# A two-layer kernel (Mamba scan, top-2 experts, linear attention, top-1 experts): routing in 6 loop steps, everything behind it 11 or more steps earlier

## What was changed

Routing of a part is put on 6 steps in place of 11: several of its handovers between engines now stand in one and the same step. The scatter issues four indirect DMAs a step, in four steps. The first tile of a batch stands 8 steps behind the end of its routing (before: 14). For the four batches the tiles stand at steps 63, 95, 127 and 159 (before 74, 106, 138, 170); a batch is still two parts. Gathers, combination, attention (`ATT`) and last layer (`MOE`) follow from these; the last layer starts 19 steps behind a part's attention (before 22), and the loop has 236 steps (before 257). Tokens are loaded 3 steps ahead of their tile (before 4). `act_s` has 6 places (before 5). `xd` and `x2n` share memory with other tiles, `tokT` gets its own; `slot`, `emap` and `sel` have a place for every batch.

```diff
-    W1R, W2R, AR, BCR, UR = 4, 2 * GRP, GRP + 1, 6, 4
+    W1R, W2R, AR, BCR, UR = 4, 2 * GRP, GRP + 2, 6, 4
...
-    D_F, D_E, D_C, D_G = 18, 29, 93, 115
-    TILE0 = 14
...
+    UNITS = [(0, 1), (2, 3), (4, 5), (6, 7)]
...
+    SCAN0, D_F = 15, 18
...
+    for unit, ntl in zip(UNITS, NTL):
+        ROUTED.append(scan_at(unit[-1]) + D_F + 6)
+        first_tile = ROUTED[-1] + NT // 2 * len(unit) + 4
+        if TILE_STEP:
+            first_tile = max(first_tile, TILE_STEP[-1] + 1)
+        OUTS_STEP += [first_tile + min(m + GRP, ntl) - 1 + 2 for m in range(0, ntl, GRP)]
+        TILE_STEP += [first_tile + m for m in range(ntl)]
+        for m, b in enumerate(unit):
+            GATHER_STEP[b] = OUTS_STEP[-1] + 4 + 6 * m
+            COMBINE_STEP[b] = GATHER_STEP[b] + 5
...
+        ATT.append(max([COMBINE_STEP[b] + 1] + [at + 11 for at in ATT[-1:]]))
+    MOE = [at + 19 for at in ATT]
...
-        xd = sb("xd", [XR, H])
+        xd = xn_a[0:XR, :, :].rearrange("p t d -> p (t d)")
...
-        x2nT = tokT = sb("x2nT", [P, H])
+        x2nT = sb("x2nT", [P, H])
+        tokT = sb("tokT", [P, H])
...
+        x2n = num.rearrange("p (t d) -> p t d", d=D)
...
-                first += [(n, b) for n in {1: ("out",), 5: ("ffn.T",), 7: ("route",), 9: ("pair",)}.get(k, ())]
+                first += [(n, b) for n in {0: ("out",), 2: ("ffn.T",), 3: ("route",), 4: ("pair",)}.get(k, ())]
...
-                    if k == TOKENS_AT[g] - 4:
-                        load_tokens(i, g)
+                        if t == TOKENS_STEP[g] - 3:
+                            load_tokens(u, g)
...
-                if 0 <= k < PARTS * NT:
-                    part, tt = k // NT, k % NT
+                if not 0 <= k < len(UNITS[u]) * NT // 2:
+                    return
...
+                for tt in (2 * k % NT, 2 * k % NT + 1):
                     for c in range(2):
                         G.indirect_dma_start(
...
-                if k == 3:
+                if k == 2:
                     rstd_of("ffn", b)
-                if k == 6:
+                if k == 3:
                     S.activation(x1nT, filled(act, "ffn.T", b), ACT.Copy).then_inc(has_read("ffn.T", b), 1)
-                if k == 9:
+                if k == 5:
                     act.wait_ge(gap_ready, b + 1)
...
             def inputs(b, k):
...
-                        after_read(dve, "in.T", b - 1)
+                        dve.wait_ge(b_stored, 16 * b)
+                        after_read(dve, "in.dt1", b - 1)
...
             def route(b, k):
...
-                if k == 2:
+                if k == 1:
                     bank = filled(dve, "out", b)
...
+                if k == 2:
+                    newton("ffn", b)
...
                 if k == 4:
-                    newton("ffn", b)
...
-                if k == 8:
                     bank = filled(dve, "route", b)
...
-                if k == 10:
+                if k == 5:
                     ranks_of_pairs(b, part)
                     weights_of_tokens(b)
```

More of the change, by code:

```diff
@@ L65, in build_program @@
[L65 to L69, removed]
+    UNITS = [(0, 1), (2, 3), (4, 5), (6, 7)]
+    NU = len(UNITS)
+    UNIT_OF = {b: u for u, unit in enumerate(UNITS) for b in unit}
+    NTL = [(2 * H * len(unit) + E * (TR - 1)) // TR for unit in UNITS]
+    TILES = [range(sum(NTL[:u]), sum(NTL[:u + 1])) for u in range(NU)]
@@ L71, in scan_at @@
+    GROUPS = [[TILES[u][m:m + GRP] for m in range(0, NTL[u], GRP)] for u in range(NU)]
+    NG = [len(groups) for groups in GROUPS]
+    GROUP = [tiles for groups in GROUPS for tiles in groups]
+    UNIT_GROUPS = [range(sum(NG[:u]), sum(NG[:u + 1])) for u in range(NU)]
+    GROUP_OF = {j: g for g, tiles in enumerate(GROUP) for j in tiles}
+    MOST = max(NTL)
+    SCAN0, D_F = 15, 18
     def scan_at(b):
         return SCAN0 + N * b
-    STEPS = scan_at(NB - 1) + D_G + LAST + 1
+    ROUTED, TILE_STEP, OUTS_STEP, GATHER_STEP, COMBINE_STEP = [], [], [], {}, {}
@@ L76, in build_program @@
+    TOKENS_STEP = [TILE_STEP[tiles[0]] for tiles in GROUP]
+    LOAD_STEP = []
+    for u in range(NU):
+        for m, j in enumerate(TILES[u]):
+            at = TILE_STEP[j - W1R] + 1 if j >= W1R else 0
+            LOAD_STEP.append(max(at, ROUTED[u] + 1 + m) if m < W1R else at)
+    ATT = []
+    for b in range(NB):
+        ATT.append(max([COMBINE_STEP[b] + 1] + [at + 11 for at in ATT[-1:]]))
+    MOE = [at + 19 for at in ATT]
+    STEPS = MOE[-1] + 13
     xT_dram = nc.dram_tensor("bc_scratch", (NB, 2 * N, H), F32, kind="Internal").ap()
-    xs_dram = [nc.dram_tensor(f"token_scratch{n}", (NTL * TR, D), F32, kind="Internal").ap() for n in range(2)]
@@ L78, in build_program @@
-    ys_dram = [nc.dram_tensor(f"expert_scratch{n}", (NTL * TR, D), F32, kind="Internal").ap() for n in range(2)]
+    xs_dram = [nc.dram_tensor(f"token_scratch{n}", (MOST * TR, D), F32, kind="Internal").ap() for n in range(2)]
+    ys_dram = [nc.dram_tensor(f"expert_scratch{n}", (MOST * TR, D), F32, kind="Internal").ap() for n in range(2)]
     RESID, NUMBER, WEIGHT, ROW = D, 2 * D, 2 * D + 1, 2 * D + 2
@@ L265, in build_program @@
         sel_ready = sem("sel_ready")
-        xs_scattered = [sem(f"xs_scattered{n}") for n in range(2)]
+        xs_scattered = [sem(f"xs_scattered{u}") for u in range(NU)]
         xg_loaded = [sem(f"xg_loaded{n}") for n in range(2)]
@@ L309, in parts_at, with units_at, attention_at, moe_at @@
         def parts_at(t, begin):
[L310 to L315, removed]
+            return [(b, t - scan_at(b) - begin) for b in range(NB)]
+        def units_at(t):
+            return [(u, t - ROUTED[u]) for u in range(NU)]
+        def attention_at(t):
+            return [(b, t - ATT[b]) for b in range(NB)]
+        def moe_at(t):
+            return [(b, t - MOE[b]) for b in range(NB)]
         def side_fills(t):
@@ L323, in side_fills @@
             for b, k in parts_at(t, D_F):
-                first += [(n, b) for n in {1: ("out",), 5: ("ffn.T",), 7: ("route",), 9: ("pair",)}.get(k, ())]
[L325 to L328, removed]
+                first += [(n, b) for n in {0: ("out",), 2: ("ffn.T",), 3: ("route",), 4: ("pair",)}.get(k, ())]
+            first += [("xg", g) for g in range(len(GROUP)) if t == TOKENS_STEP[g] - 2]
+            first += [("o", g) for g in range(len(GROUP)) if t == OUTS_STEP[g]]
+            for b, k in attention_at(t):
                 first += [(n, b) for n in {3: ("attn.T",), 5: ("k", "q"), 7: ("v",), 9: ("den",), 12: ("wide",),
@@ L331, in side_fills @@
                 last += [(n, b) for n in {14: ("gate",)}.get(k, ())]
-            for b, k in parts_at(t, D_G):
+            for b, k in moe_at(t):
                 first += [(n, b) for n in {3: ("moe.T",), 5: ("logits",), 7: ("rank",)}.get(k, ())]
@@ L374, in batch_part, with wait_last_two, gathered_of @@
             return x[b // PARTS, b % PARTS * H:(b % PARTS + 1) * H].rearrange("(t p) d -> p t d", p=P)
-        def group(g):
-            return range(GRP * g, min(GRP * g + GRP, NTL))
         def wait_outputs_of(eng, j):
-            n = side_no[f"o{j % NTL // GRP}", j // NTL]
+            n = side_no["o", GROUP_OF[j]]
             eng.wait_ge(side_filled[n % 2], n // 2 + 1)
-        def wait_last_two(eng, sems, i):
-            for j in (NG * i + NG - 2, NG * i + NG - 1):
-                eng.wait_ge(sems[j % 2], j // 2 * 16 + 16)
+        def wait_last_two(eng, sems, u):
+            for g in UNIT_GROUPS[u][-2:]:
+                eng.wait_ge(sems[g % 2], g // 2 * 16 + 16)
+        def gathered_of(u):
+            return (UNITS[u][-1] + 1) * 2 * NT * 16
         @block.sync
@@ L420, in load_bc, with load_weights @@
                              .to_broadcast([P, 2, H])).then_inc(bc_loaded[m % BCR], 16)
[L422 to L425, removed]
+            def load_weights(j):
+                u = next(u for u in range(NU) if j in TILES[u])
+                m = j - TILES[u][0]
+                if m == 0:
+                    sp.wait_ge(emap_ready, u + 1)
                 if j >= W1R:
@@ L447, in store_outputs @@
[L447 to L456, removed]
@@ L458, in experts, with load_tokens @@
-            def experts(i, k):
-                for g in range(NG):
-                    if k == TOKENS_AT[g] - 4:
-                        load_tokens(i, g)
[L462 to L467, removed]
+            def load_tokens(u, g):
+                if g == UNIT_GROUPS[u][0]:
+                    sp.wait_ge(xs_scattered[u], len(UNITS[u]) * 2 * NT * 16)
+                if g >= 2:
+                    n = side_no["xg", g - 2]
+                    sp.wait_ge(side_filled[n % 2], n // 2 + 1)
+                n, at = len(GROUP[g]), (GROUP[g][0] - TILES[u][0]) * TR
+                sp.dma_start(xg[:, g % 2, 0:n, :], xs_dram[u % 2][at:at + n * TR].rearrange("(j p) d -> p j d", p=TR))\
+                    .then_inc(xg_loaded[g % 2], 16)
@@ new lines, in store_outputs @@
+            def store_outputs(u, g):
+                after_read(sp, "o", g)
```

(158 more changed lines are left out.)

105 lines of the change are left out of this document (43 added, 62 removed).

## The program it belongs to

```python
# x: (4, 1024, 128) float32; T = 4096 tokens in all
x = x + mamba(layernorm(x))           # conv 4 taps, 16 states: h = a_t*h + b_t*u_t, scanned along 1024
x = x + experts(layernorm(x))         # 8 experts, two a token
x = x + linear_attention(layernorm(x))
x = x + switch(layernorm(x))          # 8 experts, one a token, capacity 2.0
def experts(x):
    w, sel = top_k(x @ router_w, 2); w = softmax(w)
    for e in range(8):
        a, g = split(x @ W1[e] + b1[e])          # 128 -> 2 x 336
        out += weight_of(e) * ((a * silu(g)) @ W2[e] + b2[e])
```

## The kernel as it stood

| | before |
|---|---|
| median of 3 runs | 1178.59 us (1176.33 to 1179.28) |
| the profiled execution's own time | 1176.34 us |
| its span | 1174.3 us |
| TensorE busy | 852.1 us (73%) |
| VectorE busy | 797.0 us (68%) |
| GpSimd busy | 710.9 us (61%) |
| ScalarE busy | 637.1 us (54%), of it 224.5 us in 175 table loads |
| granted TensorE clock, mean | 0.846 of full speed |

### Profiler output for the unedited kernel

How to read it: one execution, slowest core, us unless ns; L and a number is a source line. 1 busy time by engine, 2 the same in 40 slices (tenths; PEclk the granted TensorE clock), 3 DMA queues, 4 the chain that set the end, 5 groups by cost and what they waited for, 6 DMA issues and landing times. The chain is left out here.

```text
span 1174.3 us, 14526 instructions
## 1 busy us (share of the span) xinstructions
PE 852.1 (73%) x4024; PEld 555.0 (47%) x4024; DVE 797.0 (68%) x1741; ACT 637.1 (54%) x1007; POOL 710.9 (61%) x619
## 2 busy tenths in 40 slices
PE   4396786854788998778789977666868798725364
PEld 2132332321346765444566654345757688513254
DVE  5578979876857767677877787996635554656601
ACT  1467374572388889549678764334735364413331
POOL 3697878769866656987846577757106631443133
PEclk9688888976888999888899888669979699756577
DMA  9544444337443666745356556333676466200020
GB/s 284 118 119 128 125 108 118 101 96 175 116 118 117 196 190 184 227 120 141 109 156 180 145 170 190 87 89 93 196 212 198 123 168 180 64 22 12 20 73 23
DMA packets 135376, 155.26 MB, mean 132 GB/s; under 512 B 16069, under 2 KB 85822, under 8 KB 135168
## 3 DMA queue, kind: packets, MB, share of 16 engines
q1 hardware_dynamic: 128208, 138.83, 42.9%
q0 software_dynamic: 7088, 15.51, 4.2%
HBM read 134.35 MB, written 23.25 MB: 134 GB/s over the span
## 5 line engine op out<-in xcount | busy, mean ns | idle before, releaser
L559 POOL TENSOR_TENSOR ring<-chan,ring 128x512 f32<-128x512 f32 x256 | 321.7, 1275 | 169.6 <-DVE ring L1178 70.0
L917 PE MATMUL ps<-ring,consts_s 128*128 128x512 f32 x512 | 295.6, 708 | 81.0 <-POOL ring L567 80.7
L668 ACT ACT_TABLE_LOAD x175 | 224.5, 1283 | 63.2 <-PE ps L957 18.1
L707 ACT ACTIVATE ps<-chan,neg_a 128x512 f32<-128x512 f32 x256 | 175.7, 690 | 133.2 <-DVE ring L1186 65.9
L939 PE MATMUL ps<-xgT,w_s 128*112 128x128 f32 x1104 | 198.2, 305 | 51.7 <-DVE act_s L1304 29.6
L917 PEld LDWEIGHTS ps<-ring,consts_s 128*128 128x128 f32 x512 | 107.5, 226 | 211.3 <-POOL ring L567 108.2
L939 PEld LDWEIGHTS ps<-xgT,w_s 128*112 128x112 f32 x1104 | 164.1, 187 | 77.5 <-DVE act_s L1304 33.8
L567 POOL TENSOR_TENSOR ring<-ring 128x512 f32<-128x512 f32 x128 | 164.4, 1284 | 0.4
L1304 DVE TENSOR_TENSOR act_s<-ps,sg 112x384 f32<-112x384 f32 x92 | 50.7, 551 | 117.9 <-PE ps L1005 87.8
L940 PE MATMUL ps<-sel,bias_s 72*112 72x128 bf16 x552 | 126.2, 229 | 0.0
L1178 DVE TENSOR_TENSOR_SCAN ring<-ps,carry,ring 128x512 f32<-128x512 f32 x64 | 81.9, 1279 | 64.1 <-ACT ps L707 34.3
(11 more groups left out here) (231 smaller groups left out, 1196.8 us busy)
## 6 DMA issues: line engine op xcount, KB each, us to landing
ring<-bc_scratch SPq DMA_DIRECT2D x128, 512.0 KB, 5.6
w_s<-in_w SPq DMA_DIRECT2D x92, 336.0 KB, 4.0
w_s<-in_w SPq DMA_DIRECT2D x92, 168.0 KB, 4.8
xg<-token_scratch SPq DMA_DIRECT2D x20, 256.0 KB, 5.9
expert_scratch<-yo SPq DMA_DIRECT2D x20, 256.0 KB, 5.9
dispatch_scratch<-ring POOLq DMA_DIRECT2D x1, 2064.0 KB, 9.3
chan<-dispatch_scratch SPq DMA_DIRECT2D x8, 258.0 KB, 3.0
res<-in_x SPq DMA_DIRECT2D x8, 256.0 KB, 13.1
```

The source lines that it names most:

```text
L559: G.tensor_tensor(bx[:, g % UR, :], dtu[:, b % 2, h, :], bc[:, m % BCR, 0, :], ALU.mult)\
L668: S.preload_act_table_set(which)
L707: S.activation(dA[:, h, :], dt[:, b % 2, h, :], ACT.Exp, scale=neg_a[:, h, n:n + 1])\
L917: mm(yacc[:, h, :], ident, hc[:, (b * N + n) % CR, h, :], start=False, stop=(n == N - 1)).then_inc(acc_done, 1)
```

## Forecast, written ahead of the run

The prediction took the scan and the more than 350 us behind it to set the time, with tiles moving between them. Its terms, -33 + 22 + 8 - 5 - 10 = -18 us, gave about 1161 us, range 1130 to 1185 us.

## On the chip

Change in run time: +4.3%.

The kernel after takes 1231.39 us (median of 4 runs, 1225.28 to 1231.91) beside 1177.46 us before on the same chip: a ratio of 1.0428, 95% interval 1.0398 to 1.0459, 54 us slower. The profiled execution spans 1229.3 us (before: 1174.3 us).

A forecast was written before the change was run, and what follows sets the result against it.

The forecast's parts named there:

- Eleven tiles leave the stretch behind the scan and the last batch starts 33 us sooner: Between the scan's end and the last batch's first tile: 11 tiles move before the scan's end, 33 us gained.
- 58 us for the tiles: Behind the scan: 11 third-batch tiles at 5.3 us each leave that stretch, 58 us.
- 25 us given back: Behind the scan: scatter and token load, no longer hidden under the moved tiles, cost an estimated 25 us.
- scatter and token load lie bare: Behind the scan: with the tiles moved, scatter and token load lie nearly uncovered, giving back 25 us.
- Eleven more tile steps lengthen the scan by 22 us: In the scan: eleven more steps beside tiles cost up to 31 us, taken as 22 since those steps already carry attention.
- mean price: In the scan: a bare step takes 4.3 us, one beside tiles 7.1 us.
- Routing in six steps costs 8 us: In the routing: engines wait for one another within a step; eight routings at about 1 us, 8 us.
- the prediction's way to a slower kernel: Routing stalls of 4 us a part, eleven tiles costing 31 us, no tail gain: about 1197 us; chance of slower 0.22.
- The sixth place saves 5 us in the last tiles: At the output groups: removes VectorE's 24.6 us of waits, but TensorE is busy meanwhile, so 5 us saved.
- The end shortens by 10 us: Behind the last tile: earlier last-layer steps take dispatch out from between the gathers (15.8 us of index wait), saving 10 us.

## Afterwards

### Why the prediction was wrong

It forecast 1161 us, faster; the kernel took 1231 us. The main cause is the early start of the first two batches' tiles, gathers, attention and last layer: with these put back at their old steps, and all else of the change kept but for the third batch, whose tiles then stand two steps later and whose attention six, the kernel took 1192.9 us (ratio 1.0098 in place of 1.0428), about 39 of the 54 us. With routing on 11 steps, where the third batch keeps its tile steps, an early start by 6 steps costs nearly as much: 1.0323 with it, 1.0017 without. The end gains little or nothing from it, since the scans go on for some 450 us behind the first batch's tiles and some 200 us behind the second's (they end at 435 and 686 us, the scans at 883).

- **Eleven tiles leave the stretch behind the scan and the last batch starts 33 us sooner: right, its two terms in part by luck.** From the last scan to the last batch's first gated product it took 83.2 us in place of 113.4, 30 us less. The prediction made its 33 us of 58 us for the tiles and 25 us given back. From the last scan to the third batch's last gated product it took 42 us less (46.2 in place of 88.5), from there to the last batch's first one 12 us more (37.0 in place of 24.9): both terms were too large, and the errors cancel. That scatter and token load lie bare was right: TensorE waits 16.4 us for the first tokens.
- **Eleven more tile steps lengthen the scan by 22 us: this is the step that failed.** It counted how many tile steps enter the scan and gave each a mean price. The scans of the eight parts took 834.5 us in place of 763.5, 71 us more; 17 of these come with tight routing alone, so some 54 us stand where the prediction had 22. The change moves every tile step, and a price depends on what else stands on the step. With the first two batches put back, 60 tile steps lie among the scans in place of 62, and the scans take 785.6 us in place of 834.5; nearly all of the 49 us arises on and just behind the steps on which the third and the fifth part are routed. The six steps of the fifth part's routing took 56.5 us with tiles, 53.6 us with tiles but without the attention that also came there, and 35.1 us with neither; four scatter steps took 33 us with tiles or without, since GpSimd, with four indirect DMAs and three products a step, is busy for 29 of them. Before, the tile-free steps fell on a routing; the early start put them on the scatter. Attention is a lesser share: with attention and last layer alone put back, the scans end 20 us sooner. How one wait leads to the next on a routing step is read from the trace; no kernel took single waits out.
- **Routing in six steps costs 8 us: the sign right, the size too small.** Alone in the kernel before (with the scatter five steps sooner) it lengthens the scans by 17 us and the kernel by 1.05% (0.69 to 1.41%), 12 us; taken out of the kernel after (all behind it then stands five steps later) it gives back as much (1.0428 to 1.0323). That it would be four times the 8 us was the prediction's way to a slower kernel, for which it gave 1197 us (its own terms, -33 + 31 + 32 - 5, make 1204); it was not what made this one slow.
- **The sixth place saves 5 us in the last tiles: no.** With the six places kept and tiles and all later work at their old steps, the last batch's tiles took 81.2 us, before 80.8. In the kernel after, over the whole kernel, VectorE's wait for earlier outputs before a gated product (87.8 us in 19 waits before) is gone, but its wait for ScalarE's silu rose from 22.1 to 60.4 us and that for the first product from 7.7 to 22.9 us, and the last batch's 23 tiles took 95.2 us in place of 80.8. So half of the 30 us gained was given back at once. The lengthening shows in each of the five kernels that had early last batches (89.0 to 97.9 us) and in neither that had them at the old steps with part of the change (81.2 and 81.3 us). It isn't the attention alone: with attention put back late they still took 93.9 us. What it is was not settled.
- **The end shortens by 10 us: no.** From the last gated product to the end it took 167.5 us, before 167.3. With attention and last layer alone put back at their old steps, later behind the last tile, that stretch is longer (186.5 us), but the earlier ones make it no shorter.

Taken together, the last batches (with 11-step routing six steps earlier than before), the denser scatter, the later token load and the sixth place are worth nothing that was measured: 1.0017 (0.9994 to 1.0040). Within that sum, the kernel with six-step routing and all later work at the old steps took 1.0193 (1.0134 to 1.0251), against 1.0105 (1.0069 to 1.0141) for six-step routing alone in the kernel before. The intervals just overlap; the difference may be a cost of some 0.9% in the denser scatter and the small items, won back by the earlier last batches (1.0098). It was not separated further.

A rival reading of the page falls as well: 22 more table loads on ScalarE, 28 us of busy time, look like half the loss. But the kernel with the first two batches put back has 195 of them (after: 197, before: 175) and is only 1% slower than before; the one with routing on 11 steps as well, which equals the time before, has 189; and the kernel after with routing on 11 steps alone put back has 173, fewer than before, and is 3.2% slower. The Trainium skill, in "ScalarE: Activation LUTs", section "What ACT_TABLE_LOAD costs", gives about 1283 ns for a load; the trace agrees (mean 1283 ns before and after).

### What to carry to other kernels

In a step table run by in-order engines, starting a stage sooner is worth something only for the work that the end waits for; here that was the last batch at most, whose 30 us were half given back at once, and starting the others sooner only changed what they collide with. Before moving a stage, write down which resource bounds each step it leaves and each step it enters: here steps that one engine already filled took other engines' work for nothing (33 us with tiles or without), and steps of tight handovers between all engines did not (35 us without, 54 to 57 us with). A mean price per step hides this, so price the move from windows of those very steps.

### What the runs showed of the hardware

An indirect DMA of 128 rows took GpSimd 0.98 to 1.02 us in these rows; with the 0.30 us behind it that is as long as a product of 128 x 512 (1.26 to 1.29 us). A scatter step of the kernel after on GpSimd (start, length, instruction, idle before):

```profile
446.56 1.02 POOL L611 DMA_INDIRECT token_scratch<-xn_f,slot  x1 [0.15 <-issue]
447.89 0.99 POOL L611 DMA_INDIRECT token_scratch<-xn_f,slot  x1 [0.30 <-issue]
449.18 0.98 POOL L611 DMA_INDIRECT token_scratch<-xn_f,slot  x1 [0.30 <-issue]
450.47 0.98 POOL L611 DMA_INDIRECT token_scratch<-xn_f,slot  x1 [0.30 <-issue]
451.45 1.29 POOL L595 TENSOR_TENSOR ring<-ring 128x512 f32<-128x512 f32 x1
452.68 2.51 POOL L587 TENSOR_TENSOR ring<-chan,ring 128x512 f32<-128x512 f32 x2
455.35 1.02 POOL L611 DMA_INDIRECT token_scratch<-xn_f,slot  x1 [0.16 <-DVE ps L1204]
```

One DMA starts 1.29 to 1.33 us behind the other, so four of them and the three products make a step of 455.35 - 446.56 = 8.8 us, in which GpSimd hardly waits. The Trainium skill, in "Perfetto Trace Analysis", section "DMA Instruction — SWDGE (GPSIMD)", says that the profile's bar of such a DMA ends when its descriptors are written, not when the data has moved; the trace agrees as far as it goes: the median from issue to landing is 2.5 us, more than the bar of 0.98 us. No run here shows how the bar's time is made up.
